# Decoder, attention plan of layer 2: output one step earlier, statistics in the step of the sum, centring two steps behind them

### Which function is being tuned?

```
x = x + L0_xattn(layernorm(x), ctx)      # 8-wide heads, one key head
...
x = x + L2_attn(layernorm(x))            # below
x = x + L2_xattn(layernorm(x), ctx)      # the same without bias term and mask

q, k, v = x @ Wq + bq, x @ Wk + bk, x @ Wv + bv      # 16 heads of 8
scores = q k^T * 8**-0.5 + alibi_slopes * (i - j);  masked above the diagonal
out = softmax(scores) @ v;  return out @ Wo + bo
```

### What does the change do?

The output projection (with its transpose E one step ahead of it) moves from ten steps behind the last unit of its batch to nine, so the sum into x moves too. The statistics of the batch four further on move from one step behind the sum to the step of the sum, two steps earlier than before. For batches 5 to 8 the centring comes two steps behind the statistics instead of three, and T and Q keep their distances of two and four steps from the centring: all three move three steps earlier. Batches 1 to 4 keep their steps. K and V of batches 5 to 8 stay where they are. The function also serves the cross-attention of layer 0, where only E, O and the sum move by a step. The plan ends one step sooner.

```diff
-    out_at = lambda n: done_at(n) + 10
+    out_at = lambda n: done_at(n) + 9
 
     def norm1_at(n):
-        return 9 * n - 20 if n < 2 else first_at(n) - 24 if n < 4 else out_at(n - 4) + 2
-
-    stats_at, xn_at = {norm1_at(n): n for n in range(N)}, {norm1_at(n) + 3: n for n in range(N)}
+        return 9 * n - 20 if n < 2 else first_at(n) - 24 if n < 4 else out_at(n - 4) + 1
+
+    lag = lambda n: 3 if n < 4 else 2
+
+    stats_at, xn_at = {norm1_at(n): n for n in range(N)}, {norm1_at(n) + lag(n): n for n in range(N)}
     jobs = []
     for n in range(N):
-        jobs.append((norm1_at(n) + 5, "T", n))
-        jobs.append((norm1_at(n) + 7, "Q", n))
+        jobs.append((norm1_at(n) + lag(n) + 2, "T", n))
+        jobs.append((norm1_at(n) + lag(n) + 4, "Q", n))
         if kind(n) == "causal":
             jobs.append((norm1_at(n) + 6, "K", n))
             jobs.append((norm1_at(n) + 8, "V", n))
```

### What does the profiler show before the change?

One profiled execution on the slowest core, in us unless ns is written; L12 is line 12 of the kernel. 1 busy time (PEld: TensorE's weight loads), 2 busy tenths in 40 slices (PEclk: granted clock), 3 DMA queues, 4 the chain that ended last, 5 costly groups with the idle time before them and its releaser, 6 DMA issues. The chain is left out here.

```text
span 1087.5 us, 15978 instructions
## 1 busy us (share of the span) xinstructions
PE 820.2 (75%) x5969; PEld 596.4 (55%) x5969; DVE 612.6 (56%) x1423; ACT 349.2 (32%) x684; POOL 316.1 (29%) x318
## 2 busy tenths in 40 slices
PE   6865887983677185798787655999999996167994
PEld 3642453582453083577655333577877685144994
DVE  4555862323669973875566777764355446842222
ACT  0210574330121112155445532444342331011331
POOL 3263100203248725232211111000052533415231
PEclk9985898896678687899988876999999998558997
DMA  9302200360000006262562000000000000005684
GB/s 364 158 2 86 73 5 1 107 189 23 21 0 1 0 1 132 53 136 62 141 173 72 2 1 1 2 2 2 2 2 2 2 2 1 1 1 194 210 303 139
DMA packets 44967, 72.44 MB, mean 67 GB/s; under 512 B 4850, under 2 KB 37026, under 8 KB 43322
## 3 DMA queue, kind: packets, MB, share of 16 engines
q1 hardware_dynamic: 38921, 65.52, 20.3%
q0 software_dynamic: 1728, 3.59, 1.0%
q10 hardware_dynamic: 4240, 2.30, 0.8%
HBM read 58.65 MB, written 15.89 MB: 69 GB/s over the span
## 5 line engine op out<-in xcount | busy, mean ns | idle before, releaser
L861 DVE TENSOR_REDUCE space<-PS 128x2 f32<-128x512 f32 x128 | 83.5, 686 | 40.7 <-PE PS L665 40.1
L2578 DVE TENSOR_REDUCE space<-PS 128x2 f32<-128x512 f32 x64 | 43.2, 689 | 82.9 <-PE PS L2276 82.8
L845 ACT ACTIVATE annex<-PS 128x384 f32<-128x384 f32 (+1 forms) x128 | 67.1, 544 | 60.6 <-PE PS L676 29.5
L2313 PEld LDWEIGHTS PS<-space 128*128 128x128 f32 x512 | 61.2, 191 | 16.8 <-issue 16.5
L2313 PE MATMUL PS<-space 128*128 128x65 f32 x512 | 68.6, 280 | 0.0
L2293 PE MATMUL PS<-space 64*128 64x256 f32 x256 | 67.0, 402 | 0.2 <-ACT space L2396 0.2
L1980 POOL TENSOR_TENSOR space<-space 128x1536 f32<-128x1536 f32 x16 | 54.6, 3435 | 32.6 <-ACT space L1838 26.4
L2276 PE MATMUL PS<-space 64*128 64x256 f32 x256 | 62.7, 400 | 0.1
L1184 PE MATMUL PS<-space 128*128 128x128 f32 x444 | 55.5, 278 | 4.4 <-ACT space L1253 2.4
L2625 POOL TENSOR_SCALAR var_eps<-moments 128x2 f32<-128x2 f32 x16 | 3.5, 220 | 189.1 <-DVE moments L2407 189.1
L1319 DVE TENSOR_TENSOR space<-PS,space 128x512 f32<-128x512 f32 (+1 forms) x28 | 19.2, 686 | 66.1 <-ACT space L1246 60.9
(11 more groups left out here) (492 smaller groups left out, 2198.2 us busy)
## 6 DMA issues: line engine op xcount, KB each, us to landing
space<-in_e_l_ffn SPq DMA_DIRECT2D x22, 768.0 KB
space<-in_e_l_ffn SPq DMA_DIRECT2D x23, 192.0 KB, 2.6
l_ffn_sorted<-in_slots SPq DMA_DIRECT2D x2, 1584.0 KB, 24.9
space<-l_attn_scratch_k SPq DMA_DIRECT2D x8, 384.0 KB
space<-l_ffn_sorted SPq DMA_DIRECT2D x10, 264.0 KB, 4.2
weights<-in_w_l_xattn SPq DMA_DIRECT2D x1, 2504.0 KB, 13.7
weights<-in_w_l_attn SPq DMA_DIRECT2D x1, 2124.0 KB, 11.7
space<-l_xattn_scratch_q SPq DMA_DIRECT2D x4, 512.0 KB, 3.5
```

The source lines that it names most:

```text
L845: nc.scalar.activation(P[:, u % 8, 0:keys], PS[:, 3 + u % 2, 0:keys], ACT.Exp).then_inc(exp_done, 1)
L861: nc.vector.tensor_reduce(m[:, :, at_h], max_bank(u).rearrange("p (c k) -> p c k", c=2), AX_X, ALU.max).then_inc(max_done, 1)
L2313: last = nc.tensor.matmul(out, p[:, 256 * kc + 128 * qc:256 * kc + 128 * qc + 128], VB[:, b % 2, kc, h, :], start=kc == 0, stop=kc == 1)
L2578: nc.vector.tensor_reduce(MX[:, b % 2, :, h], PS[:, max_bank[a], :].rearrange("p (c k) -> p c k", c=2), AX_X, ALU.max).then_inc(max_done, 1)
```

### What were the times without the change?

| what | value |
|---|---|
| time, median of 3 runs (range) | 1087.15 us (1087.01 to 1087.27) |
| profiled execution: own time, span | 1089.32 us, 1087.5 us |
| mean granted TensorE clock | 0.858 |
| TensorE matmul busy | 820.2 us, 75% |
| VectorE busy | 612.6 us, 56% |
| ScalarE busy | 349.2 us, 32% |
| GpSimd busy | 316.1 us, 29% |
| transpose, projections and units of layer 2's plan | about 450 to 655 us |

### What was predicted before the run?

The prediction took TensorE to set the pace, with its waits for stacked queries on the path. 9.5 us of waits gone, less 2 for saves behind keys and 0.5 for the output, made 7 us: 1080.0 us, range 1075.5 to 1085.5.

### Did it help?

Faster: a run takes 0.88% less time than it did.

| | before | after |
|---|---|---|
| median of 20 runs each (range) | 1087.21 us (1083.52 to 1097.05) | 1080.88 us (1069.74 to 1086.68) |
| profiled execution: own time, span | 1089.32, 1087.5 us | 1073.34, 1071.5 us |
| mean granted TensorE clock | 0.858 | 0.868 |
| TensorE matmul busy | 820.2 us | 810.3 us |
| TensorE idle for stacked queries, layer 2's plan | 11.3 us | 3.7 us |

The change made the kernel faster: the ratio is 0.9912, with a 95% interval of 0.9892 to 0.9931. The medians are 6.3 us apart, and that ratio makes 9.6 us of 1087.21 us. The ratio is not that of the medians, and it leaves out slow executions, those over 1.5% above the fastest of their kernel (two of the changed kernel). The kernel scatters by several microseconds from run to run, and the two profiled executions are 16.0 us apart, so the profiled times overstate the gain.

A forecast was written before the change was run, and what follows sets the result against it.

The forecast's parts named there:

- The waits lie on the path, and three steps are worth 3.2 us each: Heads of batches 6 to 8: query waits of 3.58, 3.80 and 3.95 us shrink to 0.4, 0.6 and 0.8, 9.5 us gone.
- The query save queues behind stacked keys in batch 8: SyncE's queue: with 0.6 us of room left, batch 8's query save queues behind keys still in flight, charged 1 us.
- The same in batch 7: SyncE's queue: batch 7's query save also queues behind stacked keys still in flight, charged an estimated 1 us.
- The earlier output costs 0.5 us: Output transpose comes two steps after the normalisation instead of three, charged as a loss of 0.5 us in all.
- only the queries pay: Layer 2's plan: the only gain counted was 9.5 us of query waits; the earlier output was only charged, 0.5 us.
- The rival, that the queries stay behind the keys by all three steps: Every batch's queries wait behind keys, output transpose stalls TensorE in 12 batches: 6 us lost, 1093 us; slower had chance 0.08.
- The forecast of 7: Whole kernel: net gain of 7 us, from 9.5 - 2 - 0.5.
- the first term: Query waits at the heads of batches 6 to 8: 9.5 us gone, less 2 for saves behind keys.
- the second: Output transpose closer behind the normalisation: a charge of 0.5 us in all.

### Why was the prediction right, and where its steps missed?

The prediction was 1080.0 us, 1075.5 to 1085.5; the median is 1080.88, and the ratio of 0.9912 (0.9892 to 0.9931) makes it 9.6 us below the kernel before. The main cause is the one that it named: TensorE's waits at the heads of batches 6, 7 and 8 for their stacked queries, 11.3 us in the trace of before, are 3.7 us in that of after. With transpose and query projection alone put back to their old steps, 10.2 us of those waits returned. The plan of layer 2, from its first max matmul to its last second scores, took 178.6 us then, against 171.4 on average in three kernels with the whole change in it: 7.2 us for the early queries. With the old output step it is 6.5 us, 182.1 against 175.6. Of the 7.2 us, 5.9 are time in which no matmul runs; of the 6.5, 2.7. The rest is faster matmuls at a higher granted clock.

- **The waits lie on the path, and three steps are worth 3.2 us each (9.5 us in all, 2 of them given back).** It held in sum: 7.7 us of waits went, where 7.5 was forecast. The waits left are 0, 2.1 and 1.6 us, where 0.4, 1.6 and 1.8 would follow from the forecast terms. It did not hold for a single batch, as steps are not of one length. From the query projection to the matmul that waits for it, TensorE spends 9.9 us beside the wait in batch 7 before and 12.0 after, so the three steps gave 2.2 us; in batch 8 it is 8.7 and 13.5, and they gave 4.8, of which the output projection of batch 5, now in this stretch, is a part (8.7 to 11.8 us, or 3.1, with the output put back).
- **The query save queues behind stacked keys in batch 8, 1 us.** It did, and for longer: the save starts 1.1 us behind the keys and takes 5.3 us to the stacking, against 2.8 us in batches 6 and 7 of the same trace. The Trainium skill ("DMA: Bandwidth & Descriptors", the section on queues, rings and completion order) says that each DMA engine consumes the descriptors of a ring in ring order; the 2.5 us agree with it. That the wait of 1.6 us came out near the forecast of 1.8 is luck: the steps gave 1.6 us more than 3.2, and the queue took 1.5 more than 1.
- **The same in batch 7, another 1 us.** It missed: the save starts 5.4 us behind the keys, and save to stacking stayed at 2.8 us. The keys moved earlier, and the save did not come closer to them, as a new stall took the place of the removed one: from the stacking of batch 6's queries to the save of batch 7 are 18.0 us, 18.2 before. TensorE stalls 2.4 us two steps ahead of the query projection, 1.66 of it for maxima, which the stall at the head of batch 6 used to hide and which stand ahead of the queries' transpose in the same step. The four kernels with early queries and the maxima ahead have that wait (1.7 to 2.0 us), and those with late queries don't. It delays the queries and the matmul that needs them alike, so it costs time but does not lengthen the wait for them. Behind it the projection takes 1.17 us at a granted clock of 0.50 (1.2 GHz), instead of 0.70 us at 1.00 (2.4 GHz). The wait of 2.1 us is 14.1 us from projection to first max matmul less the 12.0 us of TensorE's other time; before it was 13.7 less 9.9. A part of both paths is a weight load issued right behind the stacked queries: 7.2 us from their issue to the first max matmul with it, before and after, and 5.35 us (0.17 of it still a wait) with the loads moved to the end.
- **The earlier output costs 0.5 us, by stalls of its transpose behind the normalisation.** This step had the wrong sign, and with it the assumption that only the queries pay failed. Such a stall does appear, 2.2 us near the end of the plan, but two waits of before beside it, 1.7 and 1.4 us, are gone. Over the whole plan the early output is a gain in the traces: 3.5 us with old queries (182.1 us, the mean of two kernels, against 178.6), 4.2 us with early ones (175.6 against 171.4). With early queries 3.3 us of that is time in which no matmul runs (29.2 us, and 25.8 on average with the whole change); with old queries it is 0.1, and the rest is faster matmuls. Whether their higher clock follows from the change or is scatter stays open: from before to after the plan's matmuls are busy 4.0 us less, at 0.92 instead of 0.89. The traces show two places where the earlier projection saves idle time.
  - Before, a projection that shares a step with the transpose of the maxima stands behind it and waits with it for VectorE; a step earlier it stands ahead. That order alone, in the kernel before, took away 2.9 us of idle time, the 1.4 us wait among it, but left the plan at 181.8 us instead of 182.4, since its matmuls ran 2.3 us longer. The time shows no gain (ratio 1.0006) and does not exclude one of up to 4 us (0.9962 to 1.0049).
  - At the head of batch 8 the output projection of batch 5 now runs ahead of the matmul that waits for the queries, and fills time that was a wait. The wait there is 3.8 us with only the output put back, and 1.4 to 1.6 us in the three kernels with the whole change. With old queries it is 4.0 and 4.6 us with the old output, and 3.1 with the early one. This is read from traces; no kernel moved that projection alone.
- **The rival, that the queries stay behind the keys by all three steps,** did not come about: with early queries and the output put back the ratio is 0.9953 (0.9915 to 0.9990).

Together the two shares are 10.7 us over the plan (182.1 less 171.4), beside 9.6 from the ratio and 6.3 from the medians. The forecast of 7 had the first term about right in sum (9.5 less 2, measured 6.5 to 7.2) and the second with the wrong sign. So the gain was larger than forecast, and that the median lies 0.9 us from the forecast is luck of the scatter. The times alone would not have split them: with the queries put back the ratio is 0.9959 (0.9922 to 0.9996), with the output put back 0.9953. That layer 0, where the output also moved a step, has no share rests on one kernel with that step put back there, ratio 0.9919 (0.9881 to 0.9956).

### What carries over to other kernels?

Where every batch starts with a wait for a round trip through DRAM, moving the start of that trip by k steps takes k steps off the wait, each as long as the work that happens to stand in it (three steps were 2.2 us in one batch and 4.8 in the next), until something else on the same queue stands in the way; look for what the queue issues right ahead of it and right behind it. A removed stall also ends the pause that slower engines used to catch up in, so check which wait stands next (here 1.7 us for maxima), and look which jobs share a step after the move, and in which order. A wait that is gone is not yet a gain: with the centred rows' transposes put ahead of the maxima, and the output at its old step, the waits for queries fell from 6.6 to 0.7 us and the plan stayed at 175.7 us. Work that has to be done anyway is well placed right ahead of a matmul that waits. Where a kernel scatters by more than the effect, compare a stretch between fixed landmarks in several traces, and see that no moved work crosses a landmark.

### What was not expected of the hardware?

A load issued 0.3 us behind another transfer of the same queue delayed it: stacked queries that took at most 5.35 us to the matmul that waits for them took 7.2 us with 2124 KB of weights behind them. The Trainium skill ("DMA: Bandwidth & Descriptors", the section that two DMAs through the same engine are not ordered) says that descriptors of a queue start in order but are pipelined; the 1.8 us here agree with transfers that overlap. Behind the stacked queries of batch 8 the load has 513 KB, and they took 6.1 us.

The same program's runs spread over 17 us (1069.74 to 1086.68 for the changed kernel). The busy time of the same matmuls moves with the clock, and can hide a gain in idle time: in the kernel before with only the projection put ahead of the maxima, the plan had 2.9 us less idle and 2.3 us more busy time, at a granted clock of 0.88 instead of 0.89. That the one caused the other is not shown.
